# Twelve job slots instead of six, the job stage written out without loops, one series of scatters for the last group, and a job table in two parts

## The chip, the cores and the metric

The kernel runs on one core of a Trainium2 chip. The core has five engines with an instruction stream each: TensorE (PE, matmuls; its weight loads are PEld), VectorE (DVE), ScalarE (ACT), GpSimd (POOL) and SyncE (SP), which only issues transfers. They meet through semaphores. Transfers run on 16 DMA engines. The metric is the device time of one execution, in microseconds (us); lower is better.

## The reference

An input x of 16 sequences of 128 tokens, 128 features each, goes through two blocks, in float32:

```
c  = x @ W_base.T + b_base + 2 * lora(x, As, Bs, cond_8)     # 8 low-rank pairs, weighted by cond_8
x  = x + layernorm(gated_scan(c @ Wq.T, c @ Wk.T, c @ Wv.T, sigmoid(c @ Wg.T))) @ Wo.T
                                                              # 16 heads of 8; h = a*h + k v, y = q h, over 128 tokens
e  = argmax(cond_8)                                           # one expert for each sequence
d  = (silu(x @ W_up[e].T) * (x @ W_gate[e].T)) @ W_down[e].T  # hidden 256
top2, places = top_k(d @ router_w.T, 2);  p = softmax(top2)   # two of 8 experts for each token
x  = x + sum_k p[k] * (gelu(d @ w1[places[k]].T + b1) @ w2[places[k]].T + b2)   # hidden 512
```

The last line is the job stage: 2048 tokens x 2 choices are 4096 rows, sorted by expert in DRAM and worked off in tiles of 128 rows.

## The kernel before

The 16 sequences go in four groups (g = 0 to 3) of four. For each group the first block runs (projections, scan on DVE with POOL's products `key_value`, sum over heads on PE, `y_T`, norm, `x1_T`), then the second block up to the router (`up_gate`, `hidden`, `down`, `best_two`, `choose`, `ranks_of`, `place`). `place` gives each of the group's 1024 rows a place in the DRAM table `routed`, where each of the 8 experts has its region. POOL's `scatter` (L411) writes the rows there, 8 indirect transfers of 128 rows for each group.

A **job** is one tile of 128 rows of one expert; there are 39, `JOBS`. Its steps are these:

- SP (from job 12 on, ACT for the even ones) loads the expert's 512 weight columns into `w1j` (L254).
- SP loads the rows from `routed` into `jin` (L323).
- PE turns the rows (L1113, `turn`), and DVE copies them to `jT` (L821) and the rows' destinations to `jidx` (L824).
- PE multiplies by w1 (L1124, `up`), and ACT applies gelu into `actT` (L541).
- PE multiplies by w2 and adds b2 (L1134 and L1136, `down`), and DVE scales the result into `res` (L830).
- POOL writes the rows to the DRAM table `mixed` (L420, `put`).

PE does `both(j)`: turn j+1, then up j, then down j-2. `jin`, `res`, `jidx` and `w1j` have six slots (`SLOTS`); a slot of `jin` is free when the result of the job six back is in `res`.

Which rows a job takes stands in a table (`jrow`, `jwex`) that DVE computes from the rows counted so far. It comes in three parts, `PHASES`. Jobs 0 to 8 hold only full tiles of groups 0 and 1 and run beside group 3's first and second block. Jobs 9 to 14 are full tiles of groups 0 to 2. Jobs 15 to 38 are what is left, and need group 3's rows and the pads: `pad_experts` writes 128 empty rows behind each expert's last one (L248, eight transfers).

The order of the work is written by hand, for each engine on its own. SP: six weights, six row loads, then weights and rows in turn up to job 11, the pads, jobs 12 to 14, then the third part. POOL: group 3's eight scatters with a put behind every second one. From job 18 on every engine runs a loop (`Fori`) with six jobs in a round, three rounds on PE. At the end `load_results` reads `mixed` for both choices, DVE adds them and x, and SP writes `out`.

## Time and profile before

| what | value |
|---|---|
| median of 3 runs | 239.38 us (239.27 to 239.49) |
| the profiled execution | 239.61 us, span of the trace 237.3 us |
| busy: PE, PEld | 186.3 us (78%), 149.5 us (63%) |
| busy: DVE, ACT, POOL | 129.4, 92.0, 120.4 us |
| turns of jobs (L1113) on PE | 39, from 110.31 to 215.39 us |
| idle PE ahead of L1113, for the load of rows | 13.8 us in 7 waits, the longest 10.6 |
| landing of a row load, median | 2.6 us (65 KB) |
| landing of a weight load, median | 2.8 us from SP, 3.0 us from ACT (256 KB) |

Times in the trace count from the span's start; the span is shorter than the execution by what lies around it. "[10.58 <-DMA wdd<-routed]" at a row's end means that the engine sat idle for 10.58 us ahead of it until that transfer had landed. The granted clock is TensorE's, 1.00 for 2.4 GHz and 0.50 for 1.2 GHz. `wdd<-routed` is the load of a job's rows, `state<-w` that of its weights: the slots lie in tiles that the first block has done with.

### The profile page before, as it was taken

Reading aid. Unit: us, or ns where it says so; the run is one execution under the profiler, and the core shown is the slowest. Engines: PE = TensorE matmul, PEld = TensorE weight load, DVE = VectorE, ACT = ScalarE, POOL = GpSimd, SP = SyncE. Lnnn points to the kernel's source line nnn. Section 1 sums busy time; section 2 is a strip of 40 time slices with the busy share of each in tenths; the row PEclk is TensorE's granted clock in tenths of the full one; section 3 lists DMA queues with packets and bytes.
Section 4 is the critical chain, followed back from the end, with each engine's and each line's share of the span. In section 5 each row is a group of like instructions: output and inputs, shape, how many; then the busy total and the mean of one; then the engine's idle time right before and its main releaser. Section 6 shows DMA issues by size and latency. Waiting matters only on the chain.

```text
span 237.3 us, 5527 instructions
## 1 busy us (share of the span) xinstructions
PE 186.3 (78%) x1322; PEld 149.5 (63%) x1323; DVE 129.4 (55%) x421; ACT 92.0 (39%) x262; POOL 120.4 (51%) x125
## 2 busy tenths in 40 slices
PE   0998889899699837986999997049999999999300
PEld 0242534496359526874899986049989898999200
DVE  0238993789999998894752873002233233322145
ACT  2343304532762243132743563004545445555000
POOL 5026489269667947730476177703444434444500
PEclk9999977999999985895899999758999999999855
DMA  5927399499929961164234263346755556461087
GB/s 145 381 81 216 118 271 336 138 267 330 388 107 262 307 220 58 48 207 133 74 112 114 68 159 101 101 131 198 205 166 171 152 148 220 142 194 33 20 295 235
DMA packets 28580, 41.84 MB, mean 176 GB/s; under 512 B 4195, under 2 KB 13928, under 8 KB 28169
## 3 DMA queue, kind: packets, MB, share of 16 engines
q1 hardware_dynamic: 23632, 33.29, 46.8%
q0 software_dynamic: 2336, 4.31, 5.6%
q10 hardware_dynamic: 2588, 3.96, 4.8%
q8 instruction: 10, 0.16, 0.3%
q14 instruction: 14, 0.11, 0.2%
HBM read 34.18 MB, written 7.82 MB: 177 GB/s over the span
## 4 chain that ended last, share of the span: by engine, by line
PE 45%; DMA 17%; DVE 14%; SPq 10%; issue 7%; POOL 3%; ACT 2%; ACTq 0%; POOLq 0%; DVEq 0%
PE bank L1124 10%; PE bank L1134 9%; DMA wdd<-routed 8%; PE bank L1010 7%; DVE state L688 3%; DMA state<-v_rows 3%; DMA state<-mixed 2%; PE bank L1113 2%; PE bank L1026 2%; DMA x_sb<-xT 2%; DVE prod L695 2%; SPq L251 2%; SPq L247 2%; POOL state L389 2%; SPq L254 2%
## 5 line engine op out<-in xcount | busy, mean ns | idle before, releaser
L541 ACT ACTIVATE x_sb<-bank,small_sb 128x128 f32<-128x128 f32 x156 | 44.7, 369 | 52.2 <-PE bank L1124 51.7
L420 POOL DMA_INDIRECT mixed<-wdd,jidx x39 | 37.9, 972 | 48.9 <-DVE wdd L830 43.3
L1124 PE MATMUL bank<-x_sb,state 128*128 128x128 f32 x312 | 44.0, 286 | 0.0
L389 POOL TENSOR_TENSOR state<-state,k_sb 128x512 f32<-128x512 f32 x29 | 35.9, 1271 | 15.5 <-DMA state<-v_rows 15.5
L1134 PE MATMUL bank<-w,x_sb 128*128 x312 | 43.1, 282 | 0.0
L1124 PEld LDWEIGHTS bank<-x_sb,state 128*128 128x128 f32 x312 | 40.0, 201 | 0.4
L830 DVE TENSOR_SCALAR wdd<-bank,wdd 128x128 f32<-128x128 f32 x39 | 13.7, 350 | 47.3 <-PE bank L1136 47.1
L1134 PEld LDWEIGHTS bank<-w,x_sb 128*128 128x128 f32 x312 | 38.7, 195 | 1.0 <-issue 0.6
L688 DVE TENSOR_TENSOR_SCAN state<-bank,state 128x512 f32<-128x512 f32 x32 | 38.6, 1215 | 0.2
L411 POOL DMA_INDIRECT routed<-rows,slot x32 | 31.6, 986 | 13.0 <-issue 9.6
L1113 PE MATMUL bank<-small_sb,wdd 128*128 128x128 f32 x39 | 12.0, 307 | 14.9 <-DMA wdd<-routed 13.8
L1010 PE MATMUL bank<-x1T,wug 128*128 128x128 f32 x128 | 20.2, 306 | 1.4 <-ACT x1T L499 1.3
L821 DVE COPY x_sb<-bank 128x128 f32<-128x128 f32 x39 | 11.2, 287 | 18.0 <-PE bank L1113 17.5
L695 DVE TENSOR_TENSOR prod<-state,bank 128x512 f32<-128x512 f32 x32 | 21.0, 669 | 0.0
L1010 PEld LDWEIGHTS bank<-x1T,wug 128*128 128x128 f32 x128 | 17.8, 214 | 3.2 <-issue 3.0
L1113 PEld LDWEIGHTS bank<-small_sb,wdd 128*128 128x128 f32 x39 | 5.7, 147 | 18.9 <-DMA wdd<-routed 11.7
L1026 PE MATMUL bank<-wd,hid 128*128 x64 | 14.2, 309 | 0.0
L994 PE MATMUL bank<-prod,small_sb 128*32 128x512 f32 x64 | 10.1, 701 | 2.4 <-DVE prod L695 2.4
L512 ACT ACTIVATE c_sb<-bank 128x128 f32<-128x128 f32 x16 | 4.4, 278 | 17.2 <-PE bank L1032 17.2
L961 PE MATMUL bank<-x_sb,wf 128*128 128x512 f32 x8 | 6.3, 876 | 6.0 <-DMA x_sb<-xT 6.0
L1026 PEld LDWEIGHTS bank<-wd,hid 128*128 128x128 f32 x64 | 9.8, 193 | 0.9 <-issue 0.8
L1028 PEld LDWEIGHTS bank<-wd,hid 128*128 128x128 f32 x64 | 9.7, 192 | 0.0
(151 smaller groups left out, 245.5 us busy)
## 6 DMA issues: line engine op xcount, KB each, us to landing
state<-v_rows SPq DMA_DIRECT2D x29, 256.0 KB, 5.2
state<-w SPq DMA_DIRECT2D x28, 256.0 KB, 2.8
wug<-w_upgate SPq DMA_DIRECT2D x16, 256.0 KB, 5.6
state<-w ACTq DMA_DIRECT2D x11, 256.0 KB, 3.0
wdd<-routed SPq DMA_DIRECT2D x39, 65.0 KB, 2.6
w<-w SPq DMA_DIRECT2D x1, 2048.0 KB, 9.5
wdd<-w_down_d SPq DMA_DIRECT2D x1, 1024.0 KB, 8.6
v_rows<-v_sb SPq DMA_DIRECT2D x4, 256.0 KB, 2.1
```

The source lines that it names most:

```text
L389: pool.tensor_tensor(state[:, g % 2, e, :], state[:, g % 2, e, :], k_sb[:, grp(g)], ALU.mult).then_inc(S["kv_ready"], 1)
L411: pool.indirect_dma_start(out=routed, out_offset=bass.IndirectOffsetOnAxis(ap=slot[:, g % 2, i, k:k + 1], axis=0), in_=rows[:, g % 2, i, k ...
L420: pool.indirect_dma_start(out=mixed, out_offset=bass.IndirectOffsetOnAxis(ap=jidx[:, r:r + 1], axis=0), in_=res[:, r, :], in_offset=None, ...
L541: last = act.activation(actT[:, r, c * P:(c + 1) * P], up_bank(j, r)[:, c * P:(c + 1) * P], ACT.Gelu, bias=b1[:, bass.ds(e * FC + c, 1)])
L688: dve.tensor_tensor_scan(st, hka(g)[:, :], st, 0.0, ALU.mult, ALU.add).then_inc(S["scanned"], 1)
L695: dve.tensor_tensor(prod[:, e, :], state[:, g % 2, e, :], xvq(g)[:, :], ALU.mult).then_inc(S["prod_ready"], 1)
L830: dve.tensor_scalar(res[:, slot_n, :], down_place(j, r), jin[:, slot_n, P + 1:ROW], None, ALU.mult).then_inc(s_put_res[slot_n], 1)
L1010: pe.matmul(bank[:, c * P:(c + 1) * P], wug[:, half * GB + n, c * P:(c + 1) * P], x1T[:, n * P:(n + 1) * P], start=(c == 0), stop=False, s ...
L1026: pe.matmul(bank[:, 0:P], hid[:, r, c * P:(c + 1) * P], w_of_c[:, 0:P], start=(c == 0), stop=False, skip_group_check=True)
L1113: pe.transpose(J_X[:, 0:P], jin[:, slot_n, 0:P], ident).then_inc(S["pe_jx"], 1)
L1124: last = pe.matmul(up_bank(j, r)[:, c * P:(c + 1) * P], w1j[:, slot_n, c * P:(c + 1) * P], jT[:, r, :], start=(c == 0), stop=(c == FC - 1) ...
L1134: pe.matmul(down_place(j, r), actT[:, r, c * P:(c + 1) * P], w2[:, bass.ds(e * (FC * P) + c * P, P)], start=(c == 0), stop=False)
```

## The change

Four things are changed together; what is computed stays the same.

- `jin`, `res` and `jidx` get twelve slots, `w1j` keeps six (`WEIGHTS`). The slots move to other tiles that are free by then: `jin` from `wdd` to `x_sb`, `jT` and `actT` from `x_sb` to `prod`.
- All loops of the job stage are written out. One counting semaphore (`idx_ready`, `res_ready`) stands for the six of each slot.
- The job table has two parts: jobs 0 to 8, and jobs 9 to 38. The second needs all of group 3's scatters and the pads.
- POOL issues group 3's eight scatters in one series behind put 3, and three batches (six scatters) of group 0 ahead of `key_value(3)` instead of two. SP issues four weights ahead of the first row loads instead of six.

```diff
-SLOTS = 2 * RING
+SLOTS = 4 * RING
+WEIGHTS = 2 * RING
...
-PHASES = ((0, 9), (9, 6), (15, JOBS - 15))
-EARLY = PHASES[2][0]
+PHASES = ((0, 9), (9, JOBS - 9))
+EARLY = 15
...
-        jT = x_sb[:, 0:RING * P].rearrange("p (r c) -> p r c", r=RING)
-        actT = x_sb[:, RING * P:RING * (P + FF)].rearrange("p (r c) -> p r c", r=RING)
-        jin = wdd[:, 0:SLOTS * ROW].rearrange("p (r c) -> p r c", r=SLOTS)
-        res = wdd[:, SLOTS * ROW:SLOTS * (ROW + P)].rearrange("p (r c) -> p r c", r=SLOTS)
+        jin = x_sb[:, 0:SLOTS * ROW].rearrange("p (r c) -> p r c", r=SLOTS)
+        res = wdd[:, 0:SLOTS * P].rearrange("p (r c) -> p r c", r=SLOTS)
+        job_sb = prod[:, :, :].rearrange("p e t -> p (e t)")
+        jT = job_sb[:, 0:RING * P].rearrange("p (r c) -> p r c", r=RING)
+        actT = job_sb[:, RING * P:RING * (P + FF)].rearrange("p (r c) -> p r c", r=RING)
...
-            with eng.Fori(0, E) as e:
-                r = eng.value_load(padr[0:1, bass.ds(e, 1)], min_val=0, max_val=DUMMY - P)
+            for e in range(E):
+                r = eng.value_load(padr[0:1, e:e + 1], min_val=0, max_val=DUMMY - P)
...
+        def load_weights(eng, j):
+            e = eng.value_load(jwex[0:1, j:j + 1], min_val=0, max_val=E - 1)
+            if j >= WEIGHTS:
+                eng.wait_ge(S["pe_jh"], j - WEIGHTS + 1)
+            eng.dma_start(w1j[:, j % WEIGHTS, :],
+                          w_1[bass.ds(e, 1), :, :].rearrange("e p f -> p (e f)")).then_inc(s_w1j[j % WEIGHTS], 16)
...
+            def load_job(j):
+                row = sp.value_load(jrow[0:1, j:j + 1], min_val=0, max_val=DUMMY + (E - 2) * P)
+                if j >= SLOTS:
+                    sp.wait_ge(S["res_ready"], j - SLOTS + 1)
+                sp.dma_start(jin[:, j % SLOTS, :], routed[bass.ds(row, P), :]).then_inc(s_job[j % SLOTS], 16)
 
             sp.wait_ge(S["jobs_ready"], 1)
             sp.wait_ge(S["prod_ready"], (NG - 1) * E)
-            for j in range(SLOTS):
-                weights_of(j)
+            for j in range(4):
+                load_weights(sp, j)
             sp.wait_ge(s_scatter[0], 16 * GB * TOPK)
             sp.wait_ge(s_scatter[1], 16 * GB * TOPK)
...
+            for j in range(4):
+                load_job(j)
+            for j in range(4, PHASES[1][0]):
+                load_weights(sp, j)
+                load_job(j)
+            pad_experts(sp)
             sp.wait_ge(S["jobs_ready"], 2)
...
+            sp.wait_ge(S["s_padrow"], 16 * (E + 1))
+            sp.wait_ge(s_scatter[0], 2 * (16 * GB * TOPK))
+            sp.wait_ge(s_scatter[1], 2 * (16 * GB * TOPK))
+            for j in range(PHASES[1][0], JOBS):
+                load_job(j)
+                if not act_loads(j):
+                    load_weights(sp, j)
...
-            scatter(0, range(0, 2))
+            scatter(0, range(0, 3))
             key_value(3)
             root(2)
-            scatter(0, range(2, GB))
+            scatter(0, range(3, GB))
             scatter(1, range(GB))
             root(3)
             scatter(2, range(GB))
             for j in range(4):
-                put(j, 1)
-            for i in range(GB):
-                scatter(3, range(i, i + 1))
-                put((4 + i) % SLOTS, (4 + i) // SLOTS + 1)
...
+                put(j)
+            scatter(3, range(GB))
+            for j in range(4, JOBS):
+                put(j)
...
-            tiles_of(1)
-            ends_of(1)
...
-            rows_of(1)
-            hand_out()
...
+            for j in range(6, JOBS + 2):
                 both(j)
```

POOL's stream from the scatters of group 2 on stands so before (`routed<-rows,slot` is a scatter, `mixed<-wdd,jidx` a put; the first row is group 2's series):

```order
L411 DMA routed<-rows,slot 18304x130 x8
L420 DMA mixed<-wdd,jidx 4096x128 x4
L411 DMA routed<-rows,slot 18304x130 x2
L420 DMA mixed<-wdd,jidx 4096x128
L411 DMA routed<-rows,slot 18304x130 x2
L420 DMA mixed<-wdd,jidx 4096x128
```

and so after the change:

```order
L395 DMA routed<-rows,slot 18304x130 x8
L404 DMA mixed<-wdd,jidx 4096x128 x4
L395 DMA routed<-rows,slot 18304x130 x8
L404 DMA mixed<-wdd,jidx 4096x128 x35
L67 UNCONDITIONAL_BRANCH
```

Puts 4 to 7, of which one stood behind every second scatter, now stand behind the whole series.

SP's stream ahead of the first job that needs the pads stands so before, with the semaphores that each row waits for (`jwex` and `jrow` are the table's entries, read ahead of the transfer of weights, `state<-w`, and of rows, `wdd<-routed`):

```order
L251 TENSOR_LOAD jwex [waits jobs_ready]
L251 ISA x2
L254 ISA [waits pe_jh]
L254 DMA state<-w 128x512
L320 TENSOR_LOAD jrow [waits s_scatter1,s_padrow]
L320 ISA x2
L323 ISA [waits s_put_res3]
L323 DMA wdd<-routed 128x130
```

and so after, behind the last of eight written-out pad writes (the slots of rows now lie in `x_sb`):

```order
L244 TENSOR_LOAD padr
L244 ISA x2
L245 ISA
L245 DMA routed<-pad 128x130
L322 TENSOR_LOAD jrow [waits s_scatter0,s_scatter1,s_padrow,jobs_ready]
L322 ISA x2
L325 ISA
L325 DMA x_sb<-routed 128x130
L248 TENSOR_LOAD jwex
L248 ISA x2
L251 ISA [waits pe_jh]
L251 DMA state<-w 128x512
```

The first piece is job 15's load, the second job 9's: all waits for group 3 stand at one place, six jobs earlier in the list, and no wait for a result's slot stands there.

## Rows read from the trace of the kernel before

**Rows 1.** The page: the chain that ended last, shares by engine.
```profile
PE 45%; DMA 17%; DVE 14%; SPq 10%; issue 7%; POOL 3%; ACT 2%; ACTq 0%; POOLq 0%; DVEq 0%
```

**Rows 2.** Table of stretches: length, busy time of each engine, TensorE's clock, DMA share, GB/s.
```profile
119.20:133.30 14.10, 14.10 (x129) 13.81 (x130) 6.66 (x25) 4.97 (x17) 9.07 (x10) 1.00 0.34 95
...
157.50:161.50 4.00, 3.96 (x19) 3.90 (x20) 0.35 (x2) 1.14 (x4) 0.00 (x0) 0.50 0.53 159
161.50:215.40 53.90, 52.65 (x452) 49.97 (x451) 16.16 (x75) 28.09 (x99) 23.89 (x25) 1.00 0.59 172
```

**Rows 3.** Timeline of PE, turns only: start us, length, engine, line, operation, count, idle before.
```profile
139.90 0.28 PE L1113 MATMUL bank<-small_sb,wdd 128*128 128x128 f32 x1
...
157.54 0.47 PE L1113 MATMUL bank<-small_sb,wdd 128*128 128x128 f32 x1 [10.58 <-DMA wdd<-routed]
...
161.33 0.42 PE L1113 MATMUL bank<-small_sb,wdd 128*128 128x128 f32 x1
...
163.62 0.28 PE L1113 MATMUL bank<-small_sb,wdd 128*128 128x128 f32 x1
...
192.05 0.28 PE L1113 MATMUL bank<-small_sb,wdd 128*128 128x128 f32 x1
...
194.00 0.28 PE L1113 MATMUL bank<-small_sb,wdd 128*128 128x128 f32 x1
...
215.39 0.28 PE L1113 MATMUL bank<-small_sb,wdd 128*128 128x128 f32 x1
```

**Rows 4.** Timeline of SP: first loads of weights and of rows, then the pads.
```profile
101.08 5.92 SPq L254 DMA_DIRECT2D state<-w  x6
107.83 6.21 SPq L323 DMA_DIRECT2D wdd<-routed  x6
...
140.62 0.34 SPq L323 DMA_DIRECT2D wdd<-routed  x1
141.90 11.11 SPq L248 DMA_DIRECT2D routed<-pad  x8
```

**Rows 5.** The chain that ended last, in order of time: start us, length, what.
```profile
155.30 2.20 DMA wdd<-routed
...
172.42 4.27 DMA wdd<-routed
...
223.22 2.10 DMA mixed<-wdd,jidx
225.46 0.37 ACTq L263
```

**Rows 6.** Timeline of POOL and DVE: scatters of groups 2 and 3, pad places.
```profile
118.57 0.98 POOL L411 DMA_INDIRECT routed<-rows,slot  x1 [0.30 <-issue]
...
126.23 0.97 POOL L411 DMA_INDIRECT routed<-rows,slot  x1 [0.30 <-issue]
...
137.06 0.46 DVE L923 CAST padr<-padf 1x8 int32<-1x8 f32 x1
...
137.83 0.97 POOL L411 DMA_INDIRECT routed<-rows,slot  x1 [0.30 <-issue]
...
150.60 0.97 POOL L411 DMA_INDIRECT routed<-rows,slot  x1 [0.30 <-issue]
```

**Rows 7.** Timeline where group 3's second block begins: ACT's y_sb, turn 0, y_T.
```profile
108.44 0.60 ACT L495 ACTIVATE y_sb<-bank 128x512 f32<-128x512 f32 x1 [0.91 <-PE bank L994]
...
110.31 0.45 PE L1113 MATMUL bank<-small_sb,wdd 128*128 128x128 f32 x1 [1.93 <-DMA wdd<-routed]
...
110.56 1.06 PE L1066 MATMUL bank<-small_sb,y_sb 128*128 128x128 f32 x4
```

**Rows 8.** Timeline of POOL: key_value(3) behind four scatters, and its next step.
```profile
73.50 7.43 POOL L389 TENSOR_TENSOR state<-state,k_sb 128x512 f32<-128x512 f32 x6 [1.05 <-DMA state<-v_rows]
...
86.31 0.23 POOL L401 TENSOR_SCALAR var<-mv 128x4 f32<-128x4 f32 x1 [2.65 <-DVE mv L712]
```

**Rows 9.** The page: one of the two instruction queues, with its packets, MB and share of 16 engines.
```profile
q8 instruction: 10, 0.16, 0.3%
```

268 lines of the change are left out of this document (87 added, 181 removed).

## The prediction

> **What bounds the kernel now.** I read the chain that ended last first: PE has 45% of it, then DMA 17%, DVE 14% and SP's queue 10% [rows 1]. So the question is where PE waits, and for whom. The table of stretches says it for the job stage: TensorE is busy for all 14.1 us of 119.2 to 133.3, and for 52.65 of the 53.9 us of 161.5 to 215.4, both at a granted clock of 1.00 (2.4 GHz); in the 4 us from 157.5 it has 0.50 (1.2 GHz), after an idle time [rows 2]. The turns (L1113, one for each of the 39 jobs) show the rest. Counting back from turn 38 at 215.39, turn 9 is at 139.90 and turn 12 at 157.54, ahead of which PE sat idle for 10.58 us until a job's rows had landed [rows 3]. Turn 12 to turn 38 is 26 steps in 57.85 us. The first takes 3.79 us (half clock), the second 2.29, and the other 24 take 2.16 us each, though an undisturbed one takes 1.95 (192.05 to 194.00): 24 x 0.20, some 5 us, is lost in small waits and in refilling PE behind them.
>
> The 10.58 us are SP's. SP sends job 11's load at 140.62, for it has to wait for the free slot of job 5's result, and only then the eight pad writes: 11.11 us for eight, a step of (11.11 - 0.34) / 7 = 1.54 us [rows 4]. Then come weights 12 and, at 155.30, job 12's rows, which land in 2.20 us [rows 5]. DVE had the pad rows' places at 137.06 + 0.46 = 137.52 already [rows 6]. The last scatter of group 3 starts at 150.60, since a result's scatter stands behind every second one [rows 6].
>
> **The change, part by part.**
>
> *Order of the first loads.* SP issues 4 weights instead of 6 ahead of the first job's rows. Six took 5.92 us, (5.92 - 0.34) / 5 = 1.12 each, so the first row load goes out 2.2 us earlier, at 105.6 for 107.83 [rows 4]. It lands at about 108.0. PE's turn 0 at 110.31 stood ahead of y_T (L1066, 110.56), whose input ACT had at 108.44 + 0.60 = 109.04 [rows 7]. So y_T starts at about 109.2, 1.3 us earlier, and the norm, group 3's rows, pads_ready and slot_ready behind it move with it: PE is full from 119.2 to 133.3, so the gain isn't absorbed. Bounds: 0 (something else holds y_T) and 2.2 (the shift of the load itself, with PE's half clock ending sooner). I take 1.3.
>
> *Six scatters of group 0 ahead of key_value(3) instead of four.* Two at 1.28 us each put it 2.55 us later, of which 1.05 were idle anyway; the series then ends 1.5 us later, and POOL's next step had 2.65 us of idle time ahead of it [rows 8]. It costs nothing; without that slack it would cost up to 1.5. DVE's scan of group 3 starts only behind the first product and spends most of the stage on other work.
>
> *The middle table.* tiles_of(1), ends_of(1), rows_of(1) and hand_out leave DVE, beside a full PE: 0 us. If DVE were late there, this would be a gain.
>
> *Pads, scatters, restart.* Jobs 9 to 11 now wait for everything of group 3. SP is free early (with twelve slots none of jobs 0 to 8 waits for a slot) and can start the pads when pads_ready comes: 137.52 - 1.3 = 136.2, plus 0.83 from the wait to the DMA (a step of 1.17 less the issue of 0.34 [rows 4]), plus seven steps of 1.17 as written-out loads have, so the last goes out at 145.3 and lands at 147.5 with a load's 2.20. On POOL the eight scatters start at 137.83 - 1.3 = 136.5. Eight in one go have a step of (126.23 - 118.57) / 6 = 1.28 [rows 6], so the last starts at 145.5. Its landing isn't in the trace. The nearest row is the last result scatter, 2.10 us [rows 5]; the upper bound is the slowest row load, 4.27 [rows 5]; it can't land ahead of its own end on POOL, 0.97 from its start [rows 6], but then the pads' 147.5 decides. I take 2.10: 147.6, a tie with the pads. Job 9's rows are issued 0.83 later, at 148.4, and land 2.20 later, as job 12's did with as little beside it: turn 9 at 150.7 (150.6 to 152.9), against 157.54 for the restart before.
>
> *What lies behind the restart.* PE's order within a job is turn j+1, up j, down j-2, and nothing passes a waiting turn. So up 8 and down 6 stay behind turn 9. Before, turn 12 was the one that waited; now it is turn 9: 29 steps to turn 38 instead of 26, three more at 1.95 to 1.96, which costs 5.9 us.
>
> *Twelve slots.* Row load j waits for result j-12 instead of j-6, jidx and res for the scatter 12 back. Weights still have six slots, so SP runs six jobs, some 12 us, ahead. In the old stream job 20's load could go only when result 14 had left its slot, at 172.42, and then took 4.27 us [rows 5]. The 5 us of small waits go. At the very start the queue is thin: SP needs two issues for each of jobs 9, 10 and 11 (2.3 us each, where PE needs 3.8, 2.3 and 2.0), so job 11's rows land some 1.4 us ahead of their turn; I allow 0.3 for that and 0.5 for odd losses. The stream is 3.79 + 2.29 + 27 x 1.96 + 0.8 = 59.8 us. Bounds: 59.0 with no loss, 64.3 with 27 steps at the old 2.16. The trace speaks for the lower end, as the lead is so much longer. A rule that speaks against it is in the Trainium skill, "DMA: Bandwidth & Descriptors", section "Latency and other measured facts": access to HBM takes 0.2 us on average and 2 us under high load. The row of 4.27 us beside 2.20 bears it out. By it a burst of loads behind the restart would land late, where the margin is 1.4 us, and the sum would be up to 1 us higher; later in the stream it changes nothing.
>
> *End.* From turn 38 to the span's end it was 237.3 - 215.39 = 21.9 us, unchanged in order. SP and ACT wait for twelve semaphores instead of six ahead of the result loads. Between the last landing (223.22 + 2.10) and the next DMA lay 0.14 us [rows 5]; six more waits cost between 0 and 0.6, and I take 0.2.
>
> *Sum.* 150.7 + 59.8 + 21.9 + 0.2 = 232.6 against 237.3: -4.7 (restart -6.8, stream +1.95, end +0.2). The profiled execution took 239.61, 0.23 above the median of 239.38, so the forecast is 239.38 - 4.7 = 234.7 us.
>
> **The rivals.**
>
> *A, the stream goes on stalling.* The waits would then come from the transfers' pace and not from the slots. For it: landings of 4.27 us beside 2.20. Against it: SP needs 3 issues of about 1.12 for two jobs, 3.4 us where PE needs 3.9. It gives the 64.3 us bound: 234.7 + 4.5 = 239.2, no change.
>
> *B, the restart comes late.* Scatters in one go land as slowly as the slowest load: 4.27 for 2.10, 236.9 us. For it: no row shows their landing. Against it: the result scatter's 2.10.
>
> *C, slower: written-out code isn't fetched in time.* TensorE, which ran three rounds of a loop of six jobs, now gets every job's instructions once. The nearest price is the instruction queue: 10 packets in 0.3% of 16 engines' span, 0.003 x 16 x 237.3 / 10 = 1.1 us a packet [rows 9], with a landing like a load's 3.3 us. Two such stops on PE after the restart cost 6.6 us: 241.3. It decides from 4.7 us in total. Against it: 119.2 to 133.3 is written-out code too, and PE is full there [rows 2]. The Trainium skill, "Runtime: NRT & Kernel Launch", section "Instruction fetch mechanics", says the opposite: code in sequence is fetched ahead, mostly hidden, and it is the taken branch that can stall. By it part of the old steps' excess was the loop's, and the sum stays as it is; no row here separates the two.
>
> **How the numbers follow.** Forecast 0.70, with its own range of 232.8 (early load worth 2.2, no losses in the stream, no cost at the end) to 236.0 (early load worth nothing); A 0.11; B 0.10; C 0.09. What can be told from no change is about 0.2%, 0.5 us. Faster: 0.70 + 0.10 + 0.05 of A = 0.85; same: 0.05; slower: C and 0.01 of A, 0.10. The range of 232.5 to 238.2 takes in the forecast, with the runs' own spread of 0.2 below it, B, and a stream that loses up to three quarters of what A loses.
>
> **What would show it.** In the changed kernel's trace: y_T right behind ACT's y_sb at about 109.2, with turn 0 ahead of it; the pads in a step near 1.17 and the eight scatters unbroken; turns ending with number 8 until one at 150.7; after it 27 steps near 1.96 with no wait for x_sb<-routed; the last turn near 210.5. The forecast is wrong if PE's idle time stands beyond 152.9, if the steps stay near 2.16, or if PE stops with "issue" and a packet on the instruction queue beside it.

## The result, and the profile after

The kernel after took 232.96 us (median of 4 runs, 231.09 to 236.57), the kernel before on the same chip 239.32 (4 runs, 238.60 to 239.49). The ratio is 0.971, 95% interval 0.965 to 0.978. It is faster, as forecast. But it gained 6.4 us by the medians, and 6.9 us by the ratio, where the sum had 4.7: the median lies just inside the forecast range of 232.5 to 238.2 us, and the ratio times 239.32, 232.45 us, just below it. A second comparison on another chip gave 0.972 (0.962 to 0.982), 233.8 against 239.35: 5.5 us by the medians, 6.7 by the ratio. Medians here are of all runs, ratios and intervals only of those within 1.5% of the fastest of their kernel, which on the chip of e1 to e4 leaves out 15 of the 25 runs of before and puts the ratios there 0.7 to 1.1% above those of the medians.

| | before | after |
|---|---|---|
| profiled execution, us | 239.61 | 233.28 |
| its span, us | 237.3 | 231.4 |
| time around the span, mean of all runs, us | 2.23 | 1.87 |
| turn that waits, and when it starts | 12, 157.54 | 9, 149.35 |
| turn 38, the last | 215.39 | 208.35 |

The page of the kernel after, in three lines: the chain that ended last, shares by engine; the group of TensorE's turns (busy time, mean ns | idle time ahead, what ended it); the instruction queue.

```profile
PE 63%; DVE 10%; issue 9%; DMA 8%; POOL 6%; ACT 3%; ACTq 0%; SPq 0%; POOLq 0%
...
L1061 PE MATMUL bank<-small_sb,x_sb 128*128 128x128 f32 x39 | 11.6, 298 | 13.4 <-issue 12.5
...
q8 instruction: 13, 0.21, 0.4%
```

PE's part of the chain rose from 45% to 63%, the part of the transfers fell from 17% to 8%, and SP's queue, 10% before, is gone from it [rows 1]; in four more executions of the kernel after it has 0 to 2%. All 39 turns together (L1061, the L1113 of before) wait 13.4 us, 12.5 of them in one place. The instruction queue moved three packets more than the ten of before [rows 9]. What lies around the span shrank as well: it is 2.16 to 2.34 us in every run of the kernels with loops over the jobs (before, e1, e11) and 1.77 to 2.01 in every run of those without, e8 among them.

The same kernel's table of stretches: from turn 0 to turn 8, to turn 9, to turn 38, and the end (length; busy us of PE, its weight loads, DVE, ACT, POOL; TensorE's clock; DMA share; GB/s).

```profile
107.00:134.46 27.46, 26.22 (x234) 24.86 (x230) 13.58 (x74) 14.08 (x47) 13.07 (x14) 0.96 0.33 93
134.46:149.35 14.89, 2.40 (x19) 2.06 (x19) 3.86 (x15) 1.68 (x7) 9.71 (x10) 0.69 0.38 109
149.35:208.35 59.00, 59.00 (x523) 58.61 (x524) 17.41 (x86) 32.65 (x115) 26.76 (x28) 0.96 0.66 189
208.35:231.40 23.05, 6.02 (x55) 5.75 (x53) 7.62 (x17) 2.79 (x10) 5.25 (x6) 0.72 0.46 149
```

Behind the restart PE is busy for all 59.00 us; the stalls of before are gone. The one hole is the second line: 2.40 us of work in 14.89, with POOL, busy for 9.71, as the engine that works in it.

The timeline of the kernel after, at the places of [rows 3 to 7]: the second row of reduce_y, turn 0, y_sb and y_T; the first loads; the pads, the first and last scatter of group 3; turns 8, 9, 11, 38.

```profile
105.47 1.61 PE L939 MATMUL bank<-prod,small_sb 128*32 128x512 f32 x8 [1.19 <-DVE prod L656]
107.01 0.48 PE L1061 MATMUL bank<-small_sb,x_sb 128*128 128x128 f32 x1
107.13 0.60 ACT L472 ACTIVATE y_sb<-bank 128x512 f32<-128x512 f32 x1 [1.02 <-PE bank L939]
107.78 1.12 PE L1011 MATMUL bank<-small_sb,y_sb 128*128 128x128 f32 x4 [0.29 <-ACT y_sb L472]
...
99.65 3.63 SPq L251 DMA_DIRECT2D state<-w  x4
104.12 3.63 SPq L325 DMA_DIRECT2D x_sb<-routed  x4
135.03 8.45 SPq L245 DMA_DIRECT2D routed<-pad  x8
147.36 0.36 SPq L325 DMA_DIRECT2D x_sb<-routed  x1
...
134.62 0.97 POOL L395 DMA_INDIRECT routed<-rows,slot  x1 [0.32 <-issue]
143.55 0.97 POOL L395 DMA_INDIRECT routed<-rows,slot  x1 [0.30 <-issue]
...
134.46 0.30 PE L1061 MATMUL bank<-small_sb,x_sb 128*128 128x128 f32 x1
149.35 0.45 PE L1061 MATMUL bank<-small_sb,x_sb 128*128 128x128 f32 x1 [12.49 <-issue]
155.33 0.28 PE L1061 MATMUL bank<-small_sb,x_sb 128*128 128x128 f32 x1
208.35 0.28 PE L1061 MATMUL bank<-small_sb,x_sb 128*128 128x128 f32 x1
```

Turn 0 now stands ahead of y_sb's end, and y_T follows y_sb, not a row load. The pads have a step of (8.45 - 0.34) / 7 = 1.16 us, the scatters of (143.55 - 134.62) / 7 = 1.28. The page puts the 12.49 us down to "issue", though turn 9 waits for job 9's rows. SP's line shows it: the rows of job 9 went out at 147.36, 3.81 us behind the start of the last scatter and 4.2 behind that of the last pad (135.03 + 8.45 - 0.34 = 143.14), landed 1.9 us later, and PE went on at 149.35, 1.99 us behind their issue. The trace of the kernel after also has what that of before had not, the landings of the last scatter and of the last pad (us behind their starts), and the last entry of the job table:

```profile
L395 POOL DMA_INDIRECT routed<-rows,slot x1: 973/973/973, 143.5 to 143.5; - x1
DMA to landing us min/median/max: 3.0/3.0/3.0
...
L245 SPq DMA_DIRECT2D routed<-pad x1: 332/332/332, 143.1 to 143.1; - x1
DMA to landing us min/median/max: 2.7/2.7/2.7
...
139.12 0.24 DVE L770 SCALAR_TENSOR_TENSOR jrow<-jst,first_row,jno 1x30 int32<-1x30 f32 x1
```

The scatter landed at 146.6, the pad at 145.8, and the table was ready at 139.4. The scatter came last, and job 9's rows followed its landing by 0.8 us. In all five executions of this kernel the last scatter lands behind the last pad, by 0.4 to 0.9 us.

Turn 9 came 1.35 us earlier than forecast, but turn 8, ahead of everything that the change does to the restart, was 1.93 us early too: 134.46 where the forecast had 137.69 - 1.3 = 136.39. So I measure from marks that the stages share. **Reduce** is the start of the second row of reduce_y at the end of group 3's first block; all work up to it is the same in both kernels but for two scatters, SP's first loads and the tiles of the slots. The row itself takes 1.07 to 1.94 us, by the clock that it gets, on average 1.5 in the first three executions below and 1.6 in the five of after, so single times behind it are good to less than 1 us and the means to some 0.1. These are the marks of all the profiled executions, in us; "gap" is from turn 8 to the turn that restarts the stream (12 in the kernels with before's tables, 9 in those with after's), "rest" from there to turn 38, "end" from turn 38 to the span's end.

| execution | reduce | y_T - reduce | turn 8 - reduce | gap | rest | turn 8 to 38 | end | span |
|---|---|---|---|---|---|---|---|---|
| before | 106.89 | 3.67 | 30.80 | 19.85 | 57.85 | 77.70 | 21.9 | 237.3 |
| f1_before | 104.62 | 3.73 | 31.36 | 19.95 | 57.64 | 77.59 | 21.7 | 235.3 |
| f5_before | 106.33 | 3.86 | 31.37 | 20.05 | 58.40 | 78.45 | 21.9 | 238.0 |
| f3_before | 109.59 | 3.97 | 31.11 | 20.31 | 58.81 | 79.12 | 21.8 | 241.6 |
| after | 105.47 | 2.31 | 28.99 | 14.89 | 59.00 | 73.89 | 23.1 | 231.4 |
| e9_after_again | 107.13 | 2.13 | 29.26 | 14.61 | 59.35 | 73.96 | 22.4 | 232.7 |
| f2_after | 107.81 | 1.83 | 28.75 | 14.93 | 59.21 | 74.14 | 21.8 | 232.5 |
| f4_after | 106.96 | 2.65 | 30.32 | 14.77 | 59.44 | 74.21 | 22.3 | 233.8 |
| f6_after | 105.38 | 2.65 | 29.77 | 14.62 | 59.24 | 73.86 | 21.9 | 230.9 |
| e1_b_loads4 | 105.53 | 2.57 | 30.04 | 20.05 | 58.24 | 78.29 | 21.8 | 235.7 |
| e11_b_loads4_scatter6 | 105.11 | 2.66 | 30.27 | 20.08 | 57.86 | 77.94 | 22.0 | 235.3 |
| e8_b_written_out | 106.38 | 3.53 | 30.64 | 20.10 | 56.81 | 76.91 | 22.0 | 235.9 |
| e2_a_loads6 | 105.52 | 3.38 | 30.92 | 14.97 | 59.22 | 74.19 | 21.7 | 232.3 |
| e3_a_slots6 | 107.26 | 2.64 | 28.87 | 14.93 | 61.84 | 76.77 | 22.7 | 235.6 |
| e6_a_scatter4 | 106.64 | 2.66 | 29.78 | 14.68 | 58.76 | 73.44 | 22.5 | 232.4 |
| e7_a_pads_loop | 107.52 | 2.65 | 30.32 | 15.97 | 59.12 | 75.09 | 22.0 | 234.9 |
| e10_a_mixed_puts | 106.37 | 2.65 | 30.32 | 16.63 | 58.64 | 75.27 | 21.7 | 233.7 |
| e4_three_parts | 106.49 | 2.07 | 28.96 | | | 67.88 | 21.9 | 225.2 |
| e5_three_parts_act | 105.31 | 2.66 | 29.82 | | | 63.71 | 21.6 | 220.4 |
| e12_three_parts_act2 | 105.91 | 2.65 | 30.36 | | | 63.26 | 21.9 | 221.4 |

f3_before was the longest execution of that kernel, late by some 3 us already at reduce; the means below are given without it, and with it where that matters. The five executions of after span 0.35 us in turn 8 to 38, the three others of before 0.86; in the reduce mark they span 2.43 and 2.27.

### The profile page after: what moved, and what is told of

Read it like the earlier page. It is cut to its first block, busy times and chain, and to the rows that moved or that the text cites. A ratio compares the mean times of both kernels' runs of the same rounds, so it can differ in the third digit from the quotient of the medians.

```text
span 231.4 us, 5315 instructions
## 1 busy us (share of the span) xinstructions
PE 181.1 (78%) x1322; PEld 147.8 (64%) x1322; DVE 123.9 (54%) x404; ACT 91.8 (40%) x261; POOL 120.2 (52%) x125
## 4 chain that ended last, share of the span: by engine, by line
PE 63%; DVE 10%; issue 9%; DMA 8%; POOL 6%; ACT 3%; ACTq 0%; SPq 0%; POOLq 0%
PE bank L1071 16%; PE bank L1083 15%; PE bank L955 6%; POOL state L373 4%; DMA state<-mixed 3%; PE bank L939 3%; PE bank L1061 2%; DMA x_sb<-xT 2%; PE bank L971 2%; PE bank L906 2%; DVE state L649 2%; PE bank L983 2%; DMA state<-v_rows 2%; POOL xr L380 2%; DVE prod L656 2%
## 5 line engine op out<-in xcount | busy, mean ns | idle before, releaser
L522 ACT ACTIVATE prod<-bank,small_sb 128x128 f32<-128x128 f32 x156 | 44.6, 369 | 46.5 <-PE bank L1071 39.6
L1071 PE MATMUL bank<-prod,state 128*128 128x128 f32 x312 | 42.7, 281 | 0.0
L1083 PE MATMUL bank<-w,prod 128*128 x312 | 42.1, 280 | 0.0
L793 DVE TENSOR_SCALAR wdd<-bank,x_sb 128x128 f32<-128x128 f32 x39 | 13.7, 351 | 49.2 <-PE bank L1085 49.0
L1071 PEld LDWEIGHTS bank<-prod,state 128*128 128x128 f32 x312 | 39.5, 198 | 0.3
L1083 PEld LDWEIGHTS bank<-w,prod 128*128 128x128 f32 x312 | 38.8, 195 | 0.0
L1061 PE MATMUL bank<-small_sb,x_sb 128*128 128x128 f32 x39 | 11.6, 298 | 13.4 <-issue 12.5
L783 DVE COPY prod<-bank 128x128 f32<-128x128 f32 x39 | 11.1, 285 | 15.5 <-PE bank L1061 15.5
L1061 PEld LDWEIGHTS bank<-small_sb,x_sb 128*128 128x128 f32 x39 | 5.8, 148 | 15.7 <-issue 15.3
L939 PE MATMUL bank<-prod,small_sb 128*32 128x512 f32 x64 | 10.6, 755 | 1.7 <-DVE prod L656 1.6
```

Of the source, the lines that this page charges most:

```text
L522: last = act.activation(actT[:, r, c * P:(c + 1) * P], up_bank(j)[:, c * P:(c + 1) * P], ACT.Gelu, bias=b1[:, bass.ds(e * FC + c, 1)])
L939: last = pe.matmul(B_Y[32 * j:32 * j + 32, :], sel[:, e, :], prod[:, e, :], start=(r == 0), stop=(r == 1))
L1061: pe.transpose(J_X[:, 0:P], jin[:, j % SLOTS, 0:P], ident).then_inc(S["pe_jx"], 1)
L1071: last = pe.matmul(up_bank(j)[:, c * P:(c + 1) * P], w1j[:, j % WEIGHTS, c * P:(c + 1) * P], jT[:, j % RING, :], start=(c == 0), stop=(c = ...
L1083: pe.matmul(down_place(j), actT[:, j % RING, c * P:(c + 1) * P], w2[:, bass.ds(e * (FC * P) + c * P, P)], start=(c == 0), stop=False)
```

## The experiments

### The first loads, the early scatters

**e1_b_loads4**: the kernel before with the change's load order alone.

```diff
-            for j in range(SLOTS):
+            for j in range(4):
                 weights_of(j)
...
```

> The kernel before with one edit: SP issues four weights instead of six ahead of the first row loads. My theory (turn 0 stood ahead of y_T, and the whole of group 3 behind it moves with the load): y_T (L1066) begins right behind ACT's y_sb, 1.3 to 1.5 us nearer to it than before, TensorE's half clock ends a little sooner, and the time falls by 1.3 to 1.8 us (ratio 0.992 to 0.995). Rival (in the kernel before, SP's queue of slot waits and pads sets the restart, not group 3): y_T moves, the restart at turn 12 does not, and the time stays within 0.5 us.

**e2_a_loads6**: the kernel after with six weights ahead of the rows.

```diff
-            for j in range(4):
+            for j in range(6):
                 load_weights(sp, j)
...
```

> The changed kernel with six weights ahead of the first row loads again. My theory: y_T waits for turn 0 again, the restart (turn 9) moves back by the same 1.3 to 1.8 us, and the time is that much above the changed kernel's (about 234.5 to 235 us, ratio to before 0.980). Rival: the changed kernel has slack at the restart, and nothing moves. The second question is the 1.4 us by which the changed kernel was early already ahead of this place: if that came by chance, this run may show another value of it.

Timelines of e2_a_loads6 (turn 0, y_T; SP) and of e1_b_loads4 (SP; the last scatter of group 1).

```profile
108.66 0.45 PE L1061 MATMUL bank<-small_sb,x_sb 128*128 128x128 f32 x1 [1.21 <-DMA x_sb<-routed]
108.90 1.06 PE L1011 MATMUL bank<-small_sb,y_sb 128*128 128x128 f32 x4
...
99.71 5.84 SPq L251 DMA_DIRECT2D state<-w  x6
106.38 5.14 SPq L325 DMA_DIRECT2D x_sb<-routed  x5
```

```profile
99.75 3.80 SPq L254 DMA_DIRECT2D state<-w  x4
105.82 3.62 SPq L323 DMA_DIRECT2D wdd<-routed  x4
...
101.12 0.97 POOL L411 DMA_INDIRECT routed<-rows,slot  x1 [0.30 <-issue]
```

In e2 the picture of before is back: turn 0 waits 1.21 us for its rows and y_T stands behind it. Turn 8 stands 1.5 us further from reduce than in the kernel after (30.92 for 29.42 on average), as expected. Its time was 235.43 us (10 runs), 0.991 (0.987 to 0.996) of before. e1 came to 238.93 against 240.16, ratio 1.002 (0.996 to 1.008): by the ratio no difference, and not the 1.3 to 1.8 us expected. In its trace turn 8 comes 1.1 us nearer to reduce than in before (30.04 for 31.18 on average), and turn 12 follows it in 20.05, as before, so the restart moved with it and the rival, a restart that stays, isn't borne out. I noticed that its rows went out only at 105.82, 2.27 us behind the last weight's end, so the last scatter of group 1 held them, and took from that a theory: the load order pays only with the six early scatters of group 0. Two runs test it.

**e6_a_scatter4**: the kernel after with four early scatters of group 0.

```diff
-            scatter(0, range(0, 3))
+            scatter(0, range(0, 2))
...
-            scatter(0, range(3, GB))
+            scatter(0, range(2, GB))
```

> The kernel after, with four instead of six scatters of group 0 ahead of key_value(3) on GpSimd; the other two stand behind it as before the change. Theory (the early six are needed for the early first row load, since the rows of job 0 wait for the last scatter of group 1): y_T and turn 0 come 0.4 to 1.5 us later than in the kernel after, and the time is 0.5 to 1.5 us above it. Rival (the six early scatters cost and bring nothing, as forecast): within 0.3 us of the kernel after.

**e11_b_loads4_scatter6**: the kernel before with the new load order and six early scatters, and nothing else.

> The kernel before, with the first four instead of six weights loaded ahead of the first rows, and six instead of four scatters of group 0 ahead of key_value(3). Theory (only both together bring the rows of job 0 early): turn 8 comes 29.0 us behind the second row of reduce_y, instead of 30.34 before and 30.04 with the loads alone, and turn 12 one us earlier. Rival (the scatters are neutral): 30.0, as with the loads alone.

The theory fell in both. e6 took 234.14 us (4 runs; 0.966, 0.954 to 0.978), and its y_T stands 2.65 us behind reduce, inside the 1.83 to 2.65 of the kernel after. e11 took 236.46 (0.984, 0.974 to 0.993), and its turn 8 stands 30.27 us behind reduce, not the 29.0 expected of the theory, where e1 without the scatters has 30.04. (Its expectation gives before 30.34, by a mark 0.46 us late; it is 30.80.) The table's column y_T - reduce separates cleanly by one thing: with six weights first it is 3.38 to 3.97 in all six; with four it is 1.83 to 2.66 in all fourteen. Turn 8 follows: on average 31.02 us behind reduce with six weights first (f3_before left out), 29.70 in the fourteen with four, 1.3 apart. So the load order moves it.

The six early scatters do one small thing. From y_sb's end y_T stands 0.84 us in e1, where turn 0 still waited 1.37 us for its rows, and 0.05 in e11 and in the twelve others with four weights first, e6 among them. But turn 8 is no earlier for it. They cost nothing that shows either: POOL's next step still has idle time ahead of it (2.17 us in the kernel after, 1.70 in e11, 2.65 before). By their times e11 (0.984) and e1 (1.002) differ by more than these marks explain; they ran on different chips, and I leave that open.

### Slots and loops

**e3_a_slots6**: the kernel after with six slots for rows and results.

```diff
-SLOTS = 4 * RING
+SLOTS = 2 * RING
```

> The changed kernel with six slots of rows and results instead of twelve; all jobs stay written out, the job table keeps two parts. My theory (slots that come free late made the small waits): the 29 steps from turn 9 to turn 38 take 2.1 to 2.2 us each again, 62 to 64 us in all instead of 59.0, and the time rises by 3 to 5 us, to 236 to 238. Rival (the loops' branches and register arithmetic made them): the steps stay at 1.96 and the time at about 233.

It took 237.2 us (10 runs; 0.999, 0.994 to 1.003 of before): by the ratio the whole gain is gone without the twelve slots, by the medians (237.2 against 240.16) about half of it. The marks say how much it is. The table of stretches over turn 9 to turn 38, and a turn of its timeline:

```profile
151.06:212.90 61.84, 60.32 (x523) 58.66 (x523) 18.79 (x86) 32.66 (x115) 26.76 (x28) 0.97 0.62 180
...
165.30 0.33 PE L1061 MATMUL bank<-small_sb,x_sb 128*128 128x128 f32 x1 [0.38 <-DMA x_sb<-routed]
```

PE has 1.5 us of idle time again, in front of turns that wait for their rows, and the 29 steps take 61.84 us instead of 59.25 (mean of the five): 2.6 us.

**e8_b_written_out**: the kernel before with its loops over the jobs written out, on all engines; six slots, three parts of the table, the old order of loads and scatters, pads still in a loop. It also has the counting semaphores and the tiles for the slots of the kernel after, so more than the loops differs from before.

```diff
-            with sp.Fori((EARLY + RING) // SLOTS, JOBS // SLOTS) as u:
-                for i in range(SLOTS):
...
+            for j in range(EARLY + SLOTS, JOBS):
+                load_job(j)
```

> The kernel before with its job loops written out and nothing else: six slots, three parts, the old order of scatters and loads. Theory (the stream's losses come from the register loops and the six slots in about equal parts): the 26 steps from turn 12 sum to 54.5 to 56 us instead of 57.85, and the time is 2 to 4 us below the kernel before. Rival one (the slots alone): the steps still sum to 57 to 58, the time within 0.7 us. Rival two (the loops alone): the steps sum to 53 us, 5 us below.

The 26 steps from turn 12 took 56.81 us; the three executions of before have 57.85, 57.64 and 58.40, mean 57.96. So the loops, with the semaphores and the tiles that went with them, cost 1.15 us in this one execution and not the half that I had expected, and no band of the expectation for the steps (54.5 to 56, 57 to 58, 53) holds it. A turn still waits for its rows, at six slots:

```profile
157.12:213.93 56.81, 54.88 (x468) 53.05 (x469) 16.74 (x77) 29.23 (x103) 23.86 (x25) 0.96 0.61 174
...
175.92 0.33 PE L1080 MATMUL bank<-small_sb,x_sb 128*128 128x128 f32 x1 [0.58 <-DMA x_sb<-routed]
```

Its time was 239.49 against 241.43 us (0.987, 0.981 to 0.993): 3.1 us by the ratio, of which these marks show 1.15. Another 0.3 lies around the span (1.93 us on average for 2.23). I leave the rest, 1.7 us, open.

### What ends the hole

**e7_a_pads_loop**: the kernel after with the pads in a register loop again.

```diff
-            for e in range(E):
-                r = eng.value_load(padr[0:1, e:e + 1], min_val=0, max_val=DUMMY - P)
+            with eng.Fori(0, E) as e:
+                r = eng.value_load(padr[0:1, bass.ds(e, 1)], min_val=0, max_val=DUMMY - P)
```

> The kernel after, with the eight pad stores of SyncE in a register loop again, pitch about 1.54 us instead of 1.16: the last pad is issued about 2.6 us later (near 146 us). If the pads set the restart together with the scatters, turn 9 comes 2 to 2.6 us later (151.4 to 152) and the time rises by as much, to about 235.5 us. If the last scatter's landing alone sets it, turn 9 stays at 149.4 and the time within 0.5 us of the kernel after.

**e10_a_mixed_puts**: the kernel after with two results' scatters between the last rows' scatters. The puts of jobs 6 and 7 can't stand there, as they wait for a job behind the restart.

```diff
-            scatter(3, range(GB))
-            for j in range(4, JOBS):
+            for i in range(GB):
+                scatter(3, range(i, i + 1))
+                if i < 2:
+                    put(4 + i)
+            for j in range(6, JOBS):
                 put(j)
```

> The kernel after, with the puts of jobs 4 and 5 between the scatters of group 3 again (behind the first and the second), so that the last scatter starts 2.55 us later; the pads stand unchanged. Theory (in the kernel after the last scatter's landing, 3.81 us behind its start, holds the rows of job 9, and the pads have some 1.8 us to spare): the rows of job 9 are issued 2.3 to 2.8 us later measured from turn 8, the time rises by as much, to 235 to 236 us. Rival (the pads hold it): at most 1 us later.

SP (pads, job 9's rows) and the last scatter of group 3 in e7_a_pads_loop, and then in e10_a_mixed_puts.

```profile
138.58 11.21 SPq L245 DMA_DIRECT2D routed<-pad  x8
151.84 0.36 SPq L325 DMA_DIRECT2D x_sb<-routed  x1
...
146.94 0.97 POOL L395 DMA_INDIRECT routed<-rows,slot  x1 [0.30 <-issue]
```

```profile
137.26 8.46 SPq L245 DMA_DIRECT2D routed<-pad  x8
151.41 0.36 SPq L325 DMA_DIRECT2D x_sb<-routed  x1
...
148.33 0.97 POOL L395 DMA_INDIRECT routed<-rows,slot  x1 [0.30 <-issue]
```

In e7 the last pad starts at 138.58 + 11.21 - 0.34 = 149.45, and the rows follow 2.39 us behind it; here the pads hold them, since the last scatter is 4.90 us back, and its usual distance is 3.5 to 3.8 (3.81, 3.53, 3.57, 3.75 and 3.48 in the five executions of after). This pad landed in 1.6 us, where the last one of the kernel after takes 2.4 to 3.0. So of the 2.6 us more on the pads the kernel's spare 0.4 to 0.9 and about 1 us of faster landing come off; the gap grew by 1.21 over the mean of 14.76, between the two expectations (2 to 2.6 us, or nothing), 235.38 us in all (4 runs; 0.970, 0.959 to 0.980). In e10 the scatters end 2.55 us later with the pads where they were: gap 16.63, 1.87 longer, 235.72 us (0.985, 0.975 to 0.994) beside 233.8 for the kernel after on the same chip. That is less than the 2.3 expected, since the rows went out 3.08 us behind the last scatter, not 3.6: it landed in 2.3 us. Both say the same: in the kernel after the scatters end the hole, and the pads have less than a microsecond to spare, 0.4 to 0.9 by their landings.

### The table in two parts

**e4_three_parts**: the kernel after with the three parts of before (9, 6 and 24 jobs); SP loads jobs 9 to 11 ahead of the pads and 12 to 14 behind them.

```diff
-PHASES = ((0, 9), (9, JOBS - 9))
+PHASES = ((0, 9), (9, 6), (15, JOBS - 15))
...
+            for j in range(PHASES[1][0], ONE_OUT):
+                load_job(j)
+                load_weights(sp, j)
             pad_experts(sp)
+            for j in range(ONE_OUT, EARLY):
+                load_job(j)
```

> The changed kernel with the job table in three parts again (9, 6 and 24 jobs), twelve slots and the one series of scatters kept. SP loads jobs 9 to 11 ahead of the pads, jobs 12 to 14 behind them. My theory (the two-part table costs 5.9 us, three jobs moved behind the restart, and DVE's added table work of 3.7 us is hidden): PE turns up to 11 ahead of its idle time, starts again at about 148, 26 steps of 1.96 plus the slow first ones end at 201 instead of 208, and the time falls by about 7 us, to 226. Rival (the work for the middle table or the loads ahead of the pads delay the pads, and the restart with them): the restart comes 5 us later, beyond 153, and the time stays at about 231 to 233.

**e5_three_parts_act**: the same, with rows 12 to 14 loaded by ScalarE, and weights 13 by SP between the pads. **e12_three_parts_act2**: weights 13 by ScalarE as well, nothing between the pads.

```diff
+                if ONE_OUT <= later < EARLY:
+                    if later == ONE_OUT:
+                        act.wait_ge(s_scatter[0], 2 * (16 * GB * TOPK))
+                    load_job(act, later)
```

> The kernel after, with its job table in three parts (9, 6 and 24 jobs), and with ScalarE loading the rows of jobs 12 to 14 and the even weights of the middle part behind its gelus 6 to 8, while SyncE loads rows and weights of 9 to 11, then the eight pads. Theory (the restart of the run with three parts, 150.07 us, was held by SyncE's own queue: the rows of 12 to 14 stood behind the pads): TensorE then goes on without a gap to turn 14 (about 148 us), turn 15 at 150 to 151, the last turn at 196 to 198, 220 to 223 us in all. Rival: ScalarE's issues come between its gelus and delay the turns or the pads as much as they save: 226 us or more.

> The kernel after, with its job table in three parts (9, 6 and 24 jobs) and ScalarE loading rows 12 to 14 and the weights of 12, 13 and 14; SyncE now has nothing between its eight pads. Theory (the pads with a weight load between them held the rows of job 15, issued 150.93 us): they are issued about 1.1 us earlier counted from turn 8, turn 15 follows turn 14 in 3.2 instead of 4.28 us, and the time is 221 to 224 us. Rival (the last landing, of a scatter or a pad beside ScalarE's loads, sets it and moves with nothing): 4.3 us again.

e4: 227.3 us (4 runs), 0.957 (0.941 to 0.973) of before. e5: 225.0 against 241.43 (4 runs, 222.24 to 228.46; it has no ratio). e12: 223.35 us, 0.936 (0.927 to 0.946). These are the fastest kernels of this study; e5 and e12 can't be told apart by their times. Turns 8, 11 and 12 of e4_three_parts, and then turns 8, 12, 13 and 38 of e12_three_parts_act2 with its pads and job 15's rows.

```profile
135.45 0.30 PE L1075 MATMUL bank<-small_sb,x_sb 128*128 128x128 f32 x1
...
142.53 0.28 PE L1075 MATMUL bank<-small_sb,x_sb 128*128 128x128 f32 x1
150.07 0.48 PE L1075 MATMUL bank<-small_sb,x_sb 128*128 128x128 f32 x1 [5.41 <-DMA x_sb<-routed]
```

```profile
136.27 0.30 PE L1075 MATMUL bank<-small_sb,x_sb 128*128 128x128 f32 x1
...
145.40 0.28 PE L1075 MATMUL bank<-small_sb,x_sb 128*128 128x128 f32 x1
148.96 0.28 PE L1075 MATMUL bank<-small_sb,x_sb 128*128 128x128 f32 x1
199.53 0.28 PE L1075 MATMUL bank<-small_sb,x_sb 128*128 128x128 f32 x1
...
138.47 9.10 SPq L245 DMA_DIRECT2D routed<-pad  x8
150.97 0.36 SPq L258 DMA_DIRECT2D x_sb<-routed  x1
```

With three parts, turns 9 to 11 fill the hole and turn 12 restarts at the time at which turn 9 does in the kernel after. From turn 8 to 38 e4 needs 67.88 us, the kernel after 74.01 on average: the two-part table, with the order of loads that it brings, costs 6.1. e4's restart came at 150.07 and not at the 148 expected, and turn 38 at 203.33, not 201; 1 us of each is that turn 8 was later here than in the first execution of the kernel after. ScalarE's three row loads take out another 4.2 (63.71); turn 14 stands at 148.79 there, ahead of where the kernel after restarts with turn 9. But turn 15 stands at 153.07, not at the 150 to 151 expected, and turn 38 at 198.84, not at 196 to 198. Moving weights 13 out from between the pads brought job 15's rows 1.1 us nearer to turn 8 (14.70 for 15.80), as expected, and turn 15 follows turn 14 in 2.84 us for 4.28. But turn 13 now comes 3.56 us behind turn 12 for 2.63, since one more load sits between ScalarE's gelus and PE waits for one of these, so only 0.45 us is left of it (63.26):

```profile
146.84 1.13 PE L1085 MATMUL bank<-prod,state 128*128 128x128 f32 x8 [1.16 <-ACT prod L526]
```

### Chance of one execution

**e9_after_again**, **f2_after**, **f4_after**, **f6_after**: the kernel after, unchanged. **f1_before**, **f3_before**, **f5_before**: the kernel before, unchanged.

> The kernel after, unchanged, a second time, beside the others on one chip. The two runs with the same program up to turn 0 had the second row of reduce_y at 105.47 (after) and 107.52 us (pads in a loop). Theory (chance of the execution: there TensorE's clock fell in group 1 behind a wait for x): the row comes again at one of these two places, 105.3 to 105.6 or 107.2 to 107.6, with steps of 1.96 us behind turn 9 + 5 either way, and 231 to 236 us in all. Rival: places spread evenly between.

> The kernel before, unchanged, one more profiled execution. Theory (chance of one execution ahead of turn 8): turn 8 anywhere from 135.5 to 138 us, but turn 8 to turn 38 in 77.7 to 78.3 us as in the one before (77.70). Rival (the work ahead of turn 8 differs by program, not by chance): turn 8 at 137.3 to 138.0 again.

> The kernel after, unchanged, a third profiled execution. Theory (chance): turn 8 anywhere from 134.3 to 137 us, turn 8 to turn 38 in 73.8 to 74.1 us. Rival (by program): turn 8 keeps to the mean of its first two, 135.4, within 0.5 us.

> The kernel before, unchanged, on another occasion. The same as for the first repeat: by chance, turn 8 anywhere from 135.5 to 138 us and 77.7 to 78.3 us from there to turn 38; by program, turn 8 at 137.3 to 138.0.

> The kernel after, unchanged. The same as for the repeat ahead of it: by chance, turn 8 anywhere from 134.3 to 137 us and 73.8 to 74.1 us to turn 38; by program, turn 8 within 0.5 us of 135.4.

> The kernel before, unchanged, a third repeat. With the other two it gives the mean of turn 8 for before; if the early load order is worth the forecast 1.3 us, the mean over the executions of before lies 1.0 to 1.6 us behind that of after.

> The kernel after, unchanged, the last repeat. If the early load order is worth the forecast 1.3 us, the mean of turn 8 over the five executions of after lies 1.0 to 1.6 us ahead of that of before's four.

e9's turn 9:

```profile
151.00 0.45 PE L1061 MATMUL bank<-small_sb,x_sb 128*128 128x128 f32 x1 [12.20 <-issue]
```

This execution of the unchanged kernel meets the forecast nearly to the tenth: turn 8 at 136.39 (136.39), turn 9 at 151.00 (150.7), turn 38 at 210.35 (210.5), a span of 232.7 (232.6). That is luck in part: its gap is 0.3 us longer and its rest 0.45 shorter than forecast. Over all executions the mark ahead of the change varies: reduce at 104.6, 106.3, 106.9 and 109.6 in before, 105.4, 105.5, 107.0, 107.1 and 107.8 in after. So it is chance, not the program; the reading of two fixed places that e9's expectation offered doesn't hold, as e9 itself, f4 and f5 lie between them. Turn 8 tells the same: 135.98 in f1 and 136.57 in f2 lie outside what the rivals (by program) allowed. From turn 8 to 38 the bands expected were a little narrow: 77.59, 79.12 and 78.45 us for 77.7 to 78.3 in before, 74.14, 74.21 and 73.86 for 73.8 to 74.1 in after. The last test, the mean of turn 8 over before's executions 1.0 to 1.6 us behind after's, gives 2.05 us with f3_before (138.02 to 135.97), a miss, and 1.15 without: with such a spread it can't test a term of 1.3. f4 also shows one way in which the time goes. The table of stretches, 40 to 50 us, in the kernel after and then in f4_after, and f4's products from 44 us on:

```profile
40.00:50.00 10.00, 9.02 (x61) 6.57 (x62) 7.61 (x16) 5.25 (x9) 3.29 (x4) 1.00 0.70 205
```

```profile
40.00:50.00 10.00, 6.95 (x29) 3.88 (x28) 4.54 (x8) 4.04 (x6) 3.97 (x5) 0.83 0.59 188
...
44.37 0.78 PE L990 MATMUL bank<-small_sb,x 128*128 128x128 f32 x4 [3.05 <-DVE x L682]
44.94 1.92 PE L924 MATMUL bank<-xc,wr 128*128 128x512 f32 x2
```

PE waited 3.05 us for x instead of 0.98, the granted clock of the stretch fell from 1.00 to 0.83, and L924 took 1.92 us where it takes 1.02 in the kernel after. e6, e7 and e10 have it too: they and f4 are the four of the twenty executions with the longest waits at this place (2.32 to 3.05 us), and the only ones whose clock fell there. e9 and f2 don't have it (their clock there is 1.00) and are late all the same, so it is only one of the causes; the others I haven't traced.

## Why the prediction was right or wrong

Without f3_before the spans average 236.9 (before, three) and 232.3 (after, five), 4.6 us apart; reduce, ahead of what the change does, is 0.6 us later in after, by chance as far as these runs can tell. What the change is worth within the span is the sum of the terms behind reduce, about 5.2 us, and with f3_before in, 5.5. Another 0.36 us lies around the span.

| term | forecast | measured (means of the table) |
|---|---|---|
| early loads, turn 8 | -1.3 | -1.8 (31.18 to 29.42 behind reduce) |
| hole: gap to turn 9 against gap to turn 12 | -5.5 | -5.2 (19.95 to 14.76) |
| rest: 29 steps against 26 | +1.95 | +1.3 (57.96 to 59.25) |
| end | +0.2 | +0.45 (21.8 to 22.3) |
| around the span | none | -0.36 (2.23 to 1.87) |
| sum | -4.7 | -5.6 |

**Early loads: mechanism right, size somewhat small.** y_T moved 1.4 us, the 1.3 of the forecast. The turns behind it gained 0.3 more.

**Six early scatters: right.** e6 and e11 show no effect at turn 8. Before them I had believed the contrary from one line of e1. Its held load did make turn 0 wait, and turn 8 was no later for it.

**The hole: the restart was right to half a microsecond, the landing was mis-sized.** The failed step is "Its landing isn't in the trace ... I take 2.10". The last scatter landed 2.7 to 3.0 us behind its start, and job 9's rows went out 3.5 to 3.8 us behind it, where the sum had 2.10 + 0.83 = 2.93. The pads, put at 147.5 in a tie, took longer than the sum's 2.20 too (2.4 to 3.0 us), and still had 0.4 to 0.9 us to spare: a tie nearly, but not quite. Rival B, a late scatter landing, was right in kind; it brought 0.6 to 0.9 us and not the 2.2 of its price, and 0.3 of that came back, as job 9's rows landed in 1.9 us and not 2.20.

**The stream: the allowance of 0.8 us was mis-sized.** The failed step is "I allow 0.3 for that and 0.5 for odd losses". The steps of the kernel after are 3.78, 2.20, and then 1.96 to 2.04 throughout: 59.00 us, the lower bound of the forecast; the five average 59.25 (59.00 to 59.44), so the losses were 0.25 and not 0.8. What they lose lies in the first six steps. The second takes 2.20 us in the first execution and up to 2.71 (f4), with PE busy throughout and its granted clock at 0.88 and 0.71 in that step. Rival A has nothing for it. The rule on memory under load (the Trainium skill, "DMA: Bandwidth & Descriptors", "Latency and other measured facts") would have made the stream's start up to 1 us later. Little of that shows: turn 11 (155.33) waited for nothing, and in one execution of five, f6, it waited 0.28 us for its rows.

**Slots and loops.** The forecast put the small waits down to the slots, and let the loops' share open. Six slots cost 2.6 us in the new kernel (e3), loops 1.15 in the old one (e8), each by one execution. Together with the 0.85 that neither has alone they make the 4.6 by which the old stream (57.96) exceeded 26 undisturbed steps at the new one's pace (59.25 - 3 x 1.96 = 53.37). One part of the change is in no list of it: ScalarE loads the weights of the even jobs from job 12 on in the kernel after (14 loads), but only from job 18 on in before and in e8 (11 loads), not from 12 as the description of before has it. No run undoes it alone. Rival C, code fetched too late, has nothing for it: three packets more on the instruction queue and no stop in 59.00 us. The rule that speaks for written-out code (the Trainium skill, "Runtime: NRT & Kernel Launch", "Instruction fetch mechanics") agrees in sign with e8's 1.15 us; that the fetch is what costs it isn't shown, as the loops' register arithmetic, the semaphores and the tiles went with them.

**The end: the six more waits are free.** In the kernel after, ACT's result loads went out 2.24 us behind the last result's scatter (216.14 to 218.38), just as in the kernel before (223.22 to 225.46, [rows 5]). The 1.1 us by which this execution's end is longer lies behind them: the third of ACT's five pieces landed 6.84 us after its issue, for 5.70 in the chain of before, and DVE waited 1.71 us for it. Chain and DVE of the kernel after:

```profile
219.26 6.84 DMA state<-mixed
...
226.12 0.69 DVE L893 TENSOR_TENSOR state<-state 128x512 f32<-128x512 f32 x1 [1.71 <-DMA state<-mixed]
```

In f2 and f6 the end is 21.8 and 21.9, as before, with the same twelve waits. So the longer ends of the other three don't come from the waits; why those pieces land late I haven't traced.

**What lies around the span: put at nothing.** The sum was made in spans and passed on to the time one for one, "so the forecast is 239.38 - 4.7". But without the loops over the jobs the time around the span is 0.36 us shorter, in all runs (2.23 to 1.87 us). What of the loops does it isn't shown.

**The step that failed most: one execution as the reference, with 0.2 us of spread.** The sum was made against one profiled execution, and the range allowed below its own best case only "the runs' own spread of 0.2". The table's terms came out 0.9 us below the forecast in sum, well inside that; the time by the ratio, 232.45 us, is 0.05 us beyond its end. The three times of before that stood ahead of the prediction agreed within 0.1%; later runs of it on other chips went from 236.2 to 245.1 us, those of after from 231.1 to 236.6. Of the 6.4 us by the medians, the table explains 5.6. The remaining 0.8 (1.3 of the 6.9 by the ratio) is within what executions of one kernel differ by (reduce alone: 2.3 us in before, or 5.0 with f3_before, and 2.4 in after), and is larger than any error of a term above. I can't show that it is nothing else.

**What the forecast priced but didn't question.** It had the three jobs moved behind the hole at 5.9 us in its stream, which e4 bears out with 6.1, and put against it 6.8 us for an earlier restart. It didn't ask whether the restart would come as early with three parts. It does (14.62 us behind turn 8 in e4, 14.76 in the kernel after): the two-part table by itself is a loss, paid for by the pads, scatters, slots and loops that came with it.

## What to carry to other kernels

When a hole in the critical engine can't be closed, put work into it: a restart that comes earlier but leaves three jobs behind the hole is worth less than one that comes at the same time with them done. Take a change of several parts apart, one part undone in each kernel: here one of them cost 6.1 us, more than half of what the others brought. And measure between marks that both kernels share, read from one and the same instruction; turn 8 to turn 38 repeated within 0.35 us in the kernel after where its whole executions differed by 3.

## What was unexpected of the hardware

- In the five executions of the kernel after, the eight indirect scatters of one series land 2.5 to 4.3 us behind their starts and the last one 2.7 to 3.0; the last result's scatter takes 2.1. In e10, where two results' scatters stand between them, the last takes 2.3 us; but so it does in e7, where none do, so the queue on POOL alone doesn't explain it.
- A wait of TensorE of 2 us more, some 60 us ahead of the change, came with a fall of its clock to the lower level (0.50, 1.2 GHz) for the next products: in f4_after L924 took 1.92 us for 1.02. All four executions with the longest waits there have it.
- Loads issued by ScalarE between its gelus are not free, but cheap beside the hole: with the three rows and weights 12 on it (e5), PE waited 0.44 us once for a gelu, and with weights 13 too (e12) 1.16 us.
